# Splitting the normalised input in three steps over ScalarE, VectorE and GpSimd instead of two

## The edit

ScalarE now copies each transposed chunk from PSUM to a new f32 buffer `xnT` in SBUF (four chunks of 512 columns, one buffer for all groups). VectorE casts from there to `xn_hi`, and GpSimd subtracts `xn_hi` from `xnT` to make `xn_lo`. In group 0 GpSimd does its four subtractions before it issues the loads of gate and up weights 2 and 3; in later groups after the low half of hidden chunk 5. TensorE waits for all four chunks in `xnT` before it projects q and k, since the banks of q, k and the transposes are shared; it no longer waits for the low halves there. ScalarE waits, before it writes `xnT` again, for the last group's four low halves.

```diff
--- before.py
+++ after.py
@@ -89,6 +89,7 @@
 
         x_sb = sb("x_sb", [P, TT, H], F32)
         x_out = sb("x_out", [P, TT, H], F32)
+        xnT = sb("xnT", [P, HC, S], F32)
         stats = sb("stats", [P, TT, 6], F32)
         mean_sum = sb("mean_sum", [P, TT], F32)
         mean_gap = sb("mean_gap", [P, TT], F32)
@@ -170,6 +171,7 @@
         ln_step = sem("ln_step")
         xn_made = sem("xn_made")
         xt_full = sem("xt_full")
+        xt_read = sem("xt_read")
         xhi_made = sem("xhi_made")
         xlo_made = sem("xlo_made")
         q_full = sem("q_full")
@@ -275,6 +277,12 @@
                 pool.dma_start(down_w[:, :, bass.ts(q, H // B)],
                                down_t[q].rearrange("p (c h) -> p c h", c=FC)).then_inc(down_loaded, 16)
 
+            def take_xn_lo(b):
+                for j in range(HC):
+                    pool.wait_ge(xhi_made, b * HC + (j + 1))
+                    nc.gpsimd.tensor_tensor(xn_lo[:, b % 2, j, :], xnT[:, j, :], xn_hi[:, b % 2, j, :],
+                                            ALU.subtract).then_inc(xlo_made, 1)
+
             def take_qkv_lo(b, names):
                 for n in names:
                     pool.wait_ge(qkv_hi_made, b * 3 + (n + 1))
@@ -294,7 +302,7 @@
             pool.wait_ge(x_loaded[TT - 1], 16)
             for k in range(2):
                 load_gate_up(k)
-            pool.wait_ge(xhi_made, 1)
+            take_xn_lo(0)
             for k in range(2, 4):
                 load_gate_up(k)
             take_qkv_lo(0, range(3))
@@ -309,6 +317,8 @@
                     if c == 4:
                         add_bo(b)
                     if b + 1 < B:
+                        if c == 5:
+                            take_xn_lo(b + 1)
                         if c == 6:
                             take_qkv_lo(b + 1, range(0, 2))
                         if c == 7:
@@ -316,13 +326,12 @@
 
         @block.scalar
         def _(act):
-            def take_xn_hi(b, chunks=range(HC)):
+            def evacuate_xt(b, chunks=range(HC)):
                 for j in chunks:
                     act.wait_ge(xt_full, b * HC + (j + 1))
-
-                    if j == 0 and b >= 2:
-                        act.wait_ge(up_full, (b - 1) * FC)
-                    nc.scalar.activation(xn_hi[:, b % 2, j, :], xt_bank(j), ACT.Copy).then_inc(xhi_made, 1)
+                    if j == 0 and b >= 1:
+                        act.wait_ge(xlo_made, b * HC)
+                    nc.scalar.activation(xnT[:, j, :], xt_bank(j), ACT.Copy).then_inc(xt_read, 1)
 
             def evacuate_q(b):
                 act.wait_ge(q_full, b + 1)
@@ -408,11 +417,11 @@
             act.wait_ge(gu_scale_made, 1)
             nc.scalar.activation(qkv_hi[:, 1, 0:FC], gu_scale[:], ACT.Square,
                                  accum_out=square_parts[:, 2:3]).then_inc(squares_made, 1)
-            take_xn_hi(0, range(0, 2))
+            evacuate_xt(0, range(0, 2))
             act.wait_ge(norm_step, NORM_STEPS)
             for n in range(3):
                 if n == 1:
-                    take_xn_hi(0, range(2, HC))
+                    evacuate_xt(0, range(2, HC))
                 nc.scalar.activation(wqkv_hi[:, :, bass.ts(n, D)], wqkv_sb[:, :, bass.ts(n, D)], ACT.Copy,
                                      scale=w_scale[:, 0:1]).then_inc(wqkv_hi_made, 1)
             nc.scalar.activation(wo_hi[:], wo_sb[:], ACT.Copy, scale=w_scale[:, 1:2]).then_inc(wo_hi_made, 1)
@@ -443,7 +452,7 @@
                 gate_tanh(b, 5)
                 take_hidden_hi(b, 5)
                 if b + 1 < B:
-                    take_xn_hi(b + 1)
+                    evacuate_xt(b + 1)
                 gate_tanh(b, 6)
                 take_hidden_hi(b, 6)
                 if b + 1 < B:
@@ -505,11 +514,10 @@
                     nc.vector.tensor_scalar(x_sb[:, t, :], x_sb[:, t, :], mean[:, t:t + 1], rstd[:, t:t + 1],
                                             ALU.subtract, ALU.mult).then_inc(xn_made, 1)
 
-            def take_xn_lo(b, chunks=range(HC)):
+            def take_xn_hi(b, chunks=range(HC)):
                 for j in chunks:
-                    dve.wait_ge(xhi_made, b * HC + (j + 1))
-                    nc.vector.tensor_tensor(xn_lo[:, b % 2, j, :], xt_bank(j), xn_hi[:, b % 2, j, :],
-                                            ALU.subtract).then_inc(xlo_made, 1)
+                    dve.wait_ge(xt_read, b * HC + (j + 1))
+                    nc.vector.tensor_copy(xn_hi[:, b % 2, j, :], xnT[:, j, :]).then_inc(xhi_made, 1)
 
             def take_qkv_hi(b, n):
                 dve.wait_ge((q_read, k_read, v_read)[n], b + 1)
@@ -603,10 +611,10 @@
             dve.wait_ge(norm_step, 2)
             nc.vector.tensor_scalar(w_scale[:], norm_inverse[:], W_SCALE, None, ALU.mult).then_inc(norm_step, 1)
             dve.wait_ge(norm_step, NORM_STEPS)
-            take_xn_lo(0, range(0, 2))
+            take_xn_hi(0, range(0, 2))
             for n in range(3):
                 if n == 1:
-                    take_xn_lo(0, range(2, HC))
+                    take_xn_hi(0, range(2, HC))
                 dve.wait_ge(wqkv_hi_made, n + 1)
                 nc.vector.scalar_tensor_tensor(out=wqkv_lo[:, :, bass.ts(n, D)], in0=wqkv_sb[:, :, bass.ts(n, D)],
                                                scalar=w_scale[:, 0:1], in1=wqkv_hi[:, :, bass.ts(n, D)],
@@ -674,7 +682,7 @@
                 finish_attn(b)
                 gate_chunk(b, 5)
                 if b + 1 < B:
-                    take_xn_lo(b + 1)
+                    take_xn_hi(b + 1)
                 gate_chunk(b, 6)
                 if b + 1 < B:
                     take_qkv_hi(b + 1, 0)
@@ -734,10 +742,8 @@
                 last.then_inc(full, 1)
 
             def project_qk(b):
-
-                pe.wait_ge(xlo_made, b * HC + 1)
+                pe.wait_ge(xt_read, (b + 1) * HC)
                 project_hi(b, 0, Q_BANK)
-                pe.wait_ge(xlo_made, b * HC + 2)
                 project_hi(b, 1, K_BANK)
                 project_lo(b, 0, Q_BANK, q_full)
                 project_lo(b, 1, K_BANK, k_full)
```

## The program it belongs to

```python
xn = layernorm(x)                                   # over the last axis
q, k, v = split(xn @ Wqkv + bqkv)                   # (4, 512, 128) each
s = softmax(q @ k.T / sqrt(128)) @ v @ Wo + bo
hidden = silu(xn @ gate_w.T) * (xn @ up_w.T)        # weights: ternary * row scale
y = hidden @ down_w.T
out = x + s * silu(y)
```

## The kernel as it stood

| what | value |
|---|---|
| time, median of 3 runs | 395.03 us |
| time of the profiled execution | 394.8 us |
| its span | 392.7 us |
| TensorE matmul busy | 380.4 us (97%) |
| VectorE busy | 224.7 us (57%) |
| ScalarE busy | 134.6 us (34%) |
| GpSimd busy | 104.8 us (27%) |
| xn_hi on ScalarE, median of 16 | 597 ns |
| xn_lo on VectorE, median of 16 | 682 ns |
| GpSimd subtraction for hid_lo, mean of 56 | 1165 ns |

### One profiled run, no edit

How to read it: one execution, slowest core, us unless ns; L and a number is a source line. 1 busy time by engine, 2 the same in 40 slices (tenths; PEclk the granted TensorE clock), 3 DMA queues, 4 the chain that set the end, 5 groups by cost and what they waited for, 6 DMA issues and landing times.

```text
span 392.7 us, 5205 instructions
## 1 busy us (share of the span) xinstructions
PE 380.4 (97%) x2078; PEld 202.7 (52%) x2078; DVE 224.7 (57%) x436; ACT 134.6 (34%) x235; POOL 104.8 (27%) x101
## 2 busy tenths in 40 slices
PE   8899949999999999999999999999999999999995
PEld 8565426644446545464447454564446554444444
DVE  4857896359537755439655855444326775344335
ACT  3536324333102645333111543434301363343101
POOL 3346342532100224333200133243300122433100
PEclk9899987999999999999999999999999999999999
DMA  7996795700012200200001300000000400000011
GB/s 224 180 295 74 91 91 98 105 2 1 0 56 81 81 0 23 86 0 2 0 29 67 120 2 0 3 0 2 0 27 32 157 2 0 0 2 0 2 53 53
DMA packets 23543, 20.00 MB, mean 51 GB/s; under 512 B 8800, under 2 KB 17504, under 8 KB 23520
## 3 DMA queue, kind: packets, MB, share of 16 engines
q0 software_dynamic: 14624, 5.51, 12.2%
q1 hardware_dynamic: 8464, 14.16, 10.6%
q10 hardware_dynamic: 432, 0.02, 0.1%
HBM read 20.99 MB, written 4.19 MB: 64 GB/s over the span
## 4 chain that ended last, share of the span: by engine, by line
PE 94%; DVE 2%; issue 2%; DMA 1%; SPq 0%; DVEq 0%
PE psum L705 55%; PE psum L834 25%; PE psum L725 4%; PE psum L713 3%; PE psum L774 2%; PE psum L732 2%; DMA x_sb<-in_x 1%; PE psum L784 1%; PE psum L802 1%; PE psum L800 1%; PE psum L799 1%; PE psum L789 1%; PE psum L785 1%; DVE x_sb L505 0%; SPq L226 0%
## 5 line engine op out<-in xcount | busy, mean ns | idle before, releaser
L291 POOL TENSOR_TENSOR hid_lo<-hidden,hid_hi 128x512 f16<-128x512 f32 x56 | 65.2, 1165 | 234.9 <-ACT hid_hi L383 234.9
L834 PE MATMUL psum<-down_w,hid_hi 128*128 128x512 f16 (+1 forms) x280 | 88.4, 337 | 0.0
L834 PE MATMUL psum<-down_w,hid_lo 128*128 128x512 f16 (+1 forms) x280 | 88.2, 337 | 0.0
L705 PE MATMUL psum<-xn_hi,gate_w 128*128 128x512 f16 x224 | 85.0, 380 | 0.0
L705 PE MATMUL psum<-xn_hi,up_w 128*128 128x512 f16 x224 | 85.0, 379 | 0.0
L705 PE MATMUL psum<-xn_lo,gate_w 128*128 128x512 f16 x224 | 85.0, 379 | 0.0
L705 PE MATMUL psum<-xn_lo,up_w 128*128 128x512 f16 x224 | 84.9, 379 | 0.0
L383 ACT ACTIVATE hid_hi<-hidden 128x512 f16<-128x512 f32 x56 | 35.3, 630 | 115.6 <-DVE hidden L562 115.6
L556 DVE SCALAR_TENSOR_TENSOR gate_act<-gate_act,psum 128x512 f32<-128x512 f32 x56 | 38.3, 684 | 44.6 <-ACT gate_act L378 44.5
L562 DVE SCALAR_TENSOR_TENSOR hidden<-gate_act,hid_scale,psum 128x512 f32<-128x512 f32 x56 | 41.9, 748 | 15.5 <-PE psum L705 14.1
L378 ACT ACTIVATE gate_act<-psum,tanh_scale 128x512 f32<-128x512 f32 x56 | 38.4, 686 | 25.6 <-PE psum L705 25.0
(11 more groups left out here) (113 smaller groups left out, 412.0 us busy)
## 6 DMA issues: line engine op xcount, KB each, us to landing
x_sb<-in_x SPq DMA_DIRECT2D x16, 256.0 KB, 4.1
x_out<-in_x SPq DMA_DIRECT2D x16, 256.0 KB, 4.1
out<-x_out SPq DMA_DIRECT2D x12, 256.0 KB, 2.0
gate_w<-in_gate_t POOLq DMA_DIRECT2D x7, 256.0 KB, 4.3
up_w<-in_up_t POOLq DMA_DIRECT2D x7, 256.0 KB, 4.9
down_w<-in_down_t POOLq DMA_DIRECT2D x4, 448.0 KB, 5.9
out<-x_out SPq DMA_DIRECT2D x8, 128.0 KB, 1.7
wqkv_sb<-in_wqkv SPq DMA_DIRECT2D x2, 384.0 KB, 5.4
```

Of the source, the lines that this page charges most:

```text
L291: nc.gpsimd.tensor_tensor(hid_lo[:, c, :], hidden[:, c % 2, :], hid_hi[:, c, :], ALU.subtract).then_inc(lo_made, 1)
L705: last = nc.tensor.matmul(out, stationary, moving, start=(n == 0), stop=(n == len(terms) - 1))
L834: last = nc.tensor.matmul(down_bank(n, lo, hi), half[:, c, bass.ts(t, P)], down_w[:, c, lo:hi], start=(c == 0 and half is hid_hi), stop=(c ...
```

## Timing with the edit

New time over old: 1.0095, so slower.

The change takes 398.96 us (median of 6 runs, 397.21 to 399.7) against 395.11 us for the kernel before in the same comparison: a ratio of 1.0095, interval 1.0068 to 1.012, or +3.8 us (2.7 to 4.7). The forecast was 397.8 us, range 395.6 to 400.8.

The account below looks back on a forecast made before the run. The prediction took TensorE, busy for 97% of the span, to bound the kernel. New TensorE waits of 1.9 us at the start and 3 x 0.3 us in later groups add 2.8 us, giving 397.8 us, range 395.6 to 400.8.

Parts of the forecast that it names:

- TensorE bounds the kernel, so a lighter ScalarE or VectorE gives nothing: Whole kernel: TensorE is busy 97% of the span, so shorter VectorE or ScalarE work cannot help; only new TensorE waits count.
- At the start +1.4 to +2.5 us: Group 0, before projection: evacuating all four chunks, then delayed casts 2 and 3, put the last high half at 17.7 to 18.8 us.
- In the later groups 0 to 0.8 us each, 0.3 on average: Groups 1 to 3, q and k projections: TensorE waits for the last casts if two GpSimd subtractions get in ahead.
- The way to a faster kernel: VectorE keeps the port for back-to-back casts; TensorE's long wait behind group 1's scalings absorbs the startup shift: 393.5 us, chance 0.08.
- The sum: Whole kernel: 1.9 us at the start plus 3 x 0.3 us in the later groups, 2.8 us slower.

## Looking back

### Why the prediction was right, and where its sizes were off

**The main cause.** The change took 3.8 us more than the kernel before, and most of that arises in group 0, at the start. There it gives the four subtractions for the low halves to GpSimd, just when VectorE makes the high halves for which TensorE waits, and GpSimd's subtractions, which read SBUF, make VectorE's casts and weight steps out of SBUF wait (the hold, from here on). This is shown by taking that work off GpSimd and adding it again without its use: with the low halves of group 0 on VectorE and GpSimd silent the kernel takes 1.0049 times the time before, with the same four subtractions done by GpSimd as well, into a buffer that nothing reads, 1.0109 times (+2.4 us), and the change itself took 1.0095 and 1.0086 times. The 2.4 us are more than the hold costs in the change, since in that kernel VectorE makes the low halves too, and they are held as well. Beside a subtraction of 1.3 to 1.6 us a cast takes 1.38 us and not 0.41 to 0.43, and a weight step (the low half of a third of the q, k and v weights) 1.38 to 1.64 us and not 0.75. A second, smaller part is that TensorE now waits until all four chunks are out of PSUM, some 0.65 us, read from one trace and not taken away by itself in any run. The Trainium skill, SBUF — State Buffer, "Who interferes with whom", says that VectorE and GpSimd share one pair of SBUF ports as an exclusive lock, taken by casts in their two-port mode and, against a GpSimd operation that reads SBUF, by a VectorE operation with two SBUF inputs. These traces agree: casts out of SBUF were held (up to 1377 ns), the weight steps with two SBUF inputs were held (3.20 us for two), and in the kernel whose casts read PSUM these were not (676 to 692 ns in all 16).

**"TensorE bounds the kernel, so a lighter ScalarE or VectorE gives nothing": right.** TensorE's only long wait, behind the scalings of group 1, is 5.82 us before and 5.80 us after, and the kernel got no faster. VectorE was not even relieved: its busy time rose from 224.7 to 232.1 us, as the time for which its operations are held is counted in it.

**"At the start +1.4 to +2.5 us": right for the waits, with the clock left out.** With the new path in group 0 alone the kernel took 2.3 us more (ratio 1.0058, 1.003 to 1.0085). The last high half was expected 1.4 to 2.5 us after the last chunk is out of PSUM; it came at 17.28 us, 2.07 us after that (15.21 us). The way there was not quite the one foretold: the weight step ahead of the casts, put at 0.75 us, was itself held to 1.38 us, and then one subtraction stood in the way and not up to two. But in the pair of traces the start grew by 2.74 us. The run with only the later groups changed shows the start with the full clock throughout, 12.28 us; the change's 15.65 us without the some 1.3 us that its spell at the lower clock cost is some 14.3 us (ten projection matmuls took 3.58 and not 2.16 us, of which some 0.1 us is a wait). So the new waits are about 2.0 us, and the rest is where the slow spell fell: on the projections, in and after 1.45 and 1.13 us without work, and not on the transposes as before (12.91 against 12.28 us, 0.6 us). That term was missing from the sum. Of the 2.0 us, about 0.65 us are the wait for all four chunks, read from the trace of the kernel with group 0's low halves on VectorE and GpSimd silent, where the first projection starts at 16.27 and not, as before, at 15.41 us; the other 1.4 us or so are the hold.

**"In the later groups 0 to 0.8 us each, 0.3 on average": right in size, the order of turns was not.** For its upper end the prediction let two subtractions go ahead of the last two casts, and its own figures there (251.4 against 250.77 us) give 0.6 us and not 0.8. In fact the engines took turns one by one: the last two casts of group 2 took 1.38 and 1.37 us, each behind one subtraction. TensorE lost 0 us in group 1 to this and 0.33 us in groups 2 and 3. That this is so near to the 0.3 us put down is in part luck, as 0.3 was a middle between two orders of which neither came. With the later groups alone changed the kernel took 0.7 us more (1.0017, 1.0 to 1.0034).

**The way to a faster kernel: closed at both ends.** It asked that VectorE keep its way to SBUF for casts in a row, and that TensorE's one long wait swallow the shift of the start. VectorE did not keep it, and the wait kept its length (5.80 us): the scalings ahead of it took 5.88 us where they took 5.87 us, and began later by as much as all the rest.

**The sum.** Predicted 2.8 us, measured 3.8 us (2.7 to 4.7) and, in a second comparison, 3.4 us (2.2 to 4.6); the kernels with only group 0 and only the later groups changed took 2.3 and 0.7 us more, 3.0 us together. Against these the start, put at 1.9 us, was 0.4 us too low, and the later groups, put at 0.9 us, 0.2 us too high. The traces put what the start lacked down to the clock; the rest of the 3.8 us is the open part.

**What stays open.** In the three traces with the change's whole path in group 0 (two of the change, one of the kernel that changes group 0 alone) the spells at the lower clock lay on the projections, and the later one stretched chunk 6 of group 0 to 4.49, 4.60 and 4.62 us; in five traces of other kernels, the one before among them, that chunk took 3.45 to 3.54 us. That looks like a consequence. But the one of the three that changes group 0 alone was the slowest of its five executions (399.08 us, the others 395.8 to 397.4), so a trace may show the spells at their dearest. How much of the 3.8 us they are in the median is not settled; 0.8 us lie between the 3.0 us of the two partial changes and the 3.8 us, and the intervals cover them. A term that only both halves together make is neither shown nor ruled out.

### What to carry to other kernels

Before work is moved from VectorE to an idle GpSimd, look at what both read beside it: here an operation of VectorE out of SBUF became as long as the one of GpSimd it met (1.38 us and not 0.43), while a cast with its input in PSUM kept its length (0.68 us). An engine's idle share is an average; the place to read is the stretch where the moved work will run, and here that was the start, the one place where TensorE was waiting for exactly these tiles. This kernel, bound by TensorE, had nothing to gain from a lighter VectorE and lost from each wait added ahead of a matmul.

### What the runs showed of the hardware that was not expected

- VectorE and GpSimd took turns operation by operation when both had work out of SBUF: in group 2 each cast (1.38, 1.37 us) followed one subtraction (1.27, 1.33 us), though the next cast was already waiting. In the trace of the kernel before a scaling took 3.66 us, over a DMA issue of GpSimd (1.11 us) and two additions (2.48 us); so turns are not always one to one.
- The mean granted clock does not tell what a slow spell costs. It is 0.985 in the traces of before and after, yet before about half of the second spell (3.3 of 6.8 us) lay in TensorE's idle time, and after 1.2 us of it, the rest on the transposes and chunk 6 (4.49 against 3.46 us).
- A cast out of PSUM is slower alone than one out of SBUF (0.68 against 0.43 us), and still the kernel with it was no slower than the change (1.005, 1.0025 to 1.0075, against 1.0095, 1.0068 to 1.012, and 1.0086, 1.0056 to 1.0116). In group 2 of the change an operation with one input in SBUF and the other in PSUM (`gate_act`) kept its length beside a subtraction too: 0.67 us, from 162.59 us on, beside one from 162.34 to 163.67 us.
